# Reciprocals over 128x32 with a trip through memory, a new order on GpSimd, and routing half a tile later

### What is the reference?

```python
# x, ctx: (32, 64, 256) float32; 8 heads over the 64 channels, 8 channels a head
x = x + tanh(g_xattn) * xattn(layernorm(x), ctx, ctx, gamma)
x = x + tanh(g_ffn) * ffn(layernorm(x), ...)

def xattn(q, k, v, gamma):
    sm = softmax(einsum('bhdq,bhdl->bhql', qh, kh) / sqrt(8), axis=-1)
    return gamma * einsum('bhql,bhdl->bhdq', sm, vh)

def ffn(x, ...):                       # 16 experts, the best 4 of each token
    top_val, top_idx = top_k(x @ router_weight.T + router_bias, 4)
    # softmax of top_val, gated expert of width 256, weighted sum
```

### What was edited?

One row of denominators a pair is loaded, laid out over all partitions as 128x32, and inverted in one instruction. The result is stored to memory and read back twice, each pair's row repeated on eight partitions, as `rdb`, with which GpSimd multiplies. On GpSimd the residual, one step later than before, now comes near the start of a step, the four stores next, and then the rest. The router's work is about eleven places later; the eight best logits are written straight into `top`; VectorE's and ScalarE's parts of the normalizations and splittings move to later places in a step.

```diff
+    rden_dram = nc.dram_tensor("rden_dram", [NB * HEADS, L], F32, kind="Internal").ap()
...
-        den = work[:, 6656:7168].rearrange("p (s l) -> p s l", s=2)
+        rdb = work[:, 6656:6912]
+        den = work[:, 6912:6976].rearrange("p (s i) -> p s i", s=2)
...
-        LAST = NT + 5
+        LAST = NT + 6
...
+                sp.dma_start(den[:, r], raw[DH].rearrange("a (s i) -> a s i", s=DH)).then_inc(nd_in[r], 16)
                 for b in range(2):
-                    sp.dma_start(den[64 * b:64 * (b + 1), r], raw[DH:2 * DH, HEADS * b:HEADS * (b + 1)]).then_inc(nd_in[r], 16)
                     sp.dma_start(nat[64 * b:64 * (b + 1), r], raw[0:DH, HEADS * b:HEADS * (b + 1)]).then_inc(nd_in[r], 16)
+
+            def reciprocals_out(u):
+
+                sp.wait_ge(S["recip"], u + 1)
+                to = rden_dram[PAIRS * u:PAIRS * (u + 1)].rearrange("a (s i) -> (a s) i", s=DH)
+                sp.dma_start(to, den[:, u % 2]).then_inc(S["rd_out"], 16)
+
+            def reciprocals_in(u):
+
+                sp.wait_ge(S["rd_out"], 16 * (u + 1))
+                if u >= 1:
+                    sp.wait_ge(S["x1_ready"], u)
+                for b in range(2):
+                    src = rden_dram[PAIRS * u + HEADS * b:PAIRS * u + HEADS * (b + 1)].unsqueeze(0).to_broadcast([DH, HEADS, L])
+                    sp.dma_start(rdb[64 * b:64 * (b + 1)], src).then_inc(rdb_in, 16)
...
                     stack_load(t + 1, 1)
+                if s.on(3):
+                    reciprocals_out(t - 3)
...
                     sp.dma_start(wdn[:, t], down[t].rearrange("(c p) f -> p c f", p=P)).then_inc(S["w_in"], 16)
+                if s.on(3):
+                    reciprocals_in(t - 3)
...
# GpSimd, after the kr subtraction of tile t + 2
+                if s.on(4):
+
+                    u, uh, r = s.tile(4)
+                    pool.wait_ge(nd_in[r], 48 * (uh + 1))
+                    pool.wait_ge(rdb_in, 32 * (u + 1))
+                    link = chain(pool, S["x1_link"], 1, u)
+                    link(nc.gpsimd.tensor_tensor(nat[:, r], nat[:, r], rdb[:], ALU.mult))
+                    nc.gpsimd.tensor_tensor(xs[:, u], xs[:, u], nat[:, r], ALU.add).then_inc(S["x1_ready"], 1)
+                if s.on(6):
+                    scatter_rows(s)
+                if s.on(-2):
+                    u, uh, r = s.tile(-2)
                     rstd(rs1, u, r, S["var1"], S["rstd1"])
...
-                if s.on(5):
-                    scatter_rows(s)
-                if s.on(3):
-
-                    u, uh, r = s.tile(3)
-                    pool.wait_ge(nd_in[r], 64 * (uh + 1))
-                    pool.wait_ge(S["recip"], 2 * (u + 1))
-                    link = chain(pool, S["x1_link"], 1, u)
-                    link(nc.gpsimd.tensor_tensor(nat[:, r], nat[:, r], den[:, r], ALU.mult))
-                    nc.gpsimd.tensor_tensor(xs[:, u], xs[:, u], nat[:, r], ALU.add).then_inc(S["x1_ready"], 1)
...
# ScalarE: K2 from place 2 to 4, Q1 from 6 to 12, Q2 from 8 to 14; hT from place 11 of step u + 4 to 5 of u + 5
# VectorE: statistics of tile t + 2 from places 1-3 to 3-5, qf from 5 to 11;
#          of tile t - 4 from 4-6 to 6-8, pay from 8 to 13
-                        nc.vector.max(best[:], lg[:]).then_inc(S["route_link"], 1)
+                        nc.vector.max(top[:, u], lg[:]).then_inc(S["route_link"], 1)
...
-                        nc.vector.tensor_copy(top[:, bass.ds(u, 1)], best[:].unsqueeze(1))
...
-                    if s.on(3) and at in (10, 11):
+                    if s.on(3) and at == 12:
                         u, uh, r = s.tile(3)
-                        dve.wait_ge(nd_in[r], 64 * (uh + 1))
-                        mine = den[:, r, P * (at - 10):P * (at - 9)]
-                        nc.vector.reciprocal(mine, mine).then_inc(S["recip"], 1)
+                        dve.wait_ge(nd_in[r], 48 * (uh + 1))
+                        nc.vector.reciprocal(den[:, r], den[:, r]).then_inc(S["recip"], 1)
...
# TensorE: transposes of pay from place 10 of step u + 4 to 3 of u + 5, logits from 12 of u + 4 to 6 of u + 5,
#          ranks from place 4 to 14 of step u + 5; slots on VectorE from 5-7 of u + 5 to 0-2 of u + 6
```

More of the change, by code:

```diff
@@ L144, in flamingo_gated_kernel @@
         top = sb("top", [P, NT, 8], F32)
-        best = sb("best", [P, 8], F32)
         tidx = sb("tidx", [P, 8], U32)
@@ L185, in flamingo_gated_kernel @@
             v_T v_T_copied o_copied recip x1_ready x1_link stats2 stats2_link rstd2 h_ready h_T
-            h_T_copied logits route_link route1 ranks route2 scattered counts table_link tile_rows_ready tile_rows_T table_ready stacks_set minus_set half_set zpay_set late_link late_consts
+            h_T_copied logits route_link pick_ready route1 ranks route2 scattered counts table_link tile_rows_ready tile_rows_T table_ready stacks_set minus_set half_set zpay_set late_link late_consts
             x_T x_T_copied gu_ready act_T act_T_copied y_ready y_copied biased gate_ready sig_ready act_link
-            act_ready dest_ready wts_link wts_ready exp_w diag_ready summed fin_shared fin_ready zero_in x_in_next x_in_late setup_link sum_link""".split()
+            act_ready dest_ready wts_link wts_ready exp_w diag_ready summed fin_shared fin_ready rd_out zero_in x_in_next x_in_late setup_link sum_link""".split()
         S = {n: sem(n) for n in names}
@@ L193, in flamingo_gated_kernel @@
         o_out = sem("o_out")
+        rdb_in = sem("rdb_in")
         nd_in = [sem(f"nd_in{i}") for i in range(2)]
@@ L493, in scatter_rows @@
             def scatter_rows(s):
-                u, uh, r = s.tile(5)
+                u, uh, r = s.tile(6)
                 pool.wait_ge(S["route2"], u + 1)
@@ L579, in body @@
                                 nc.scalar.copy(parts[:, r, K1], ctx[:, u % 4]).then_inc(S["k1_ready"], 1)
-                            if at == 2:
+                            if at == 4:
                                 act_e.wait_ge(S["kr_ready"], u + 1)
                                 nc.scalar.copy(parts[:, r, K2], kr[:]).then_inc(S["k2_ready"], 1)
-                            if at == 6:
+                            if at == 12:
                                 act_e.wait_ge(S["q_ready"], u + 1)
                                 nc.scalar.copy(parts[:, r, Q1], qf[:]).then_inc(S["q1_ready"], 1)
-                            if at == 8:
+                            if at == 14:
                                 act_e.wait_ge(S["rem_ready"], u + 1)
@@ L619, in body @@
                             nc.scalar.copy(osb[:], PV[:]).then_inc(S["o_copied"], 1)
-                        if at == 11 and s.on(4):
-                            u = s.tile(4)[0]
+                        if at == 5 and s.on(5):
+                            u = s.tile(5)[0]
                             act_e.wait_ge(S["h_T"], u + 1)
@@ L676, in route @@
             def route(s, at):
[L679 to L682, removed]
+                u, uh, r = s.tile(5)
+                if s.on(5):
+                    done = 8 * u
+                    if at == 8:
                         dve.wait_ge(S["logits"], u + 1)
                         nc.vector.tensor_tensor(lg[:], RB[:, 0:E], br[:], ALU.add).then_inc(S["route_link"], 1)
-                    if at == 15:
+                    if at == 9:
                         dve.wait_ge(S["route_link"], done + 1)
-                        nc.vector.max(best[:], lg[:]).then_inc(S["route_link"], 1)
[L688 to L691, removed]
+                        nc.vector.max(top[:, u], lg[:]).then_inc(S["route_link"], 1)
+                    if at == 10:
                         dve.wait_ge(S["route_link"], done + 2)
-                        nc.vector.tensor_copy(top[:, bass.ds(u, 1)], best[:].unsqueeze(1))
-                        nc.vector.max_index(tidx[:], best[:], lg[:]).then_inc(S["route_link"], 1)
-                    if at == 1:
+                        nc.vector.max_index(tidx[:], top[:, u], lg[:]).then_inc(S["route_link"], 1)
+                    if at == 11:
                         dve.wait_ge(S["route_link"], done + 3)
@@ L698, in route @@
                                                 ALU.is_equal).then_inc(S["route_link"], 1)
-                    if at == 2:
+                    if at == 12:
                         dve.wait_ge(S["route_link"], done + 4)
                         with nc.allow_low_precision("counts up to 16"):
-                            nc.vector.tensor_reduce(pick[:, r], hot[:].rearrange("p k e -> p e k"), AX.X, ALU.add).then_inc(S["route_link"], 1)
+                            nc.vector.tensor_reduce(pick[:, r], hot[:].rearrange("p k e -> p e k"), AX.X, ALU.add).then_inc(S["pick_ready"], 1)
@@ L703, in route @@
                         nc.vector.tensor_tensor(tmp[:], hot[:], k_base, ALU.mult).then_inc(S["route_link"], 1)
-                    if at == 3:
-                        dve.wait_ge(S["route_link"], done + 6)
[L706 to L710, removed]
@@ L711, in route @@
```

(53 more changed lines are left out.)

### What does the profiler show before the change?

How to read it: one execution, slowest core, us unless ns; L and a number is a source line. 1 busy time by engine, 2 the same in 40 slices (tenths; PEclk the granted TensorE clock), 3 DMA queues, 4 the chain that set the end, 5 groups by cost and what they waited for, 6 DMA issues and landing times.

```text
span 587.5 us, 13121 instructions
## 1 busy us (share of the span) xinstructions
PE 481.0 (82%) x3248; PEld 239.0 (41%) x3249; DVE 467.1 (80%) x1271; ACT 279.6 (48%) x656; POOL 240.6 (41%) x334
## 2 busy tenths in 40 slices
PE   0558878877787778888416999999999999999985
PEld 0112222222232322332212466666666665666664
DVE  4767888999999998984354688787787777878778
ACT  2216875777777776767200333333333333333343
POOL 6622233666666665444542033333233323333330
PEclk9999997999999997999855799999999999999999
DMA  3298565666666665565653223222232222322597
GB/s 105 58 282 230 167 185 160 188 184 191 193 189 191 193 192 171 171 201 148 201 171 97 76 88 91 79 83 85 73 97 82 76 84 87 89 85 89 162 340 231
DMA packets 84465, 86.12 MB, mean 147 GB/s; under 512 B 11177, under 2 KB 74688, under 8 KB 84416
## 3 DMA queue, kind: packets, MB, share of 16 engines
q1 hardware_dynamic: 76464, 67.95, 40.3%
q0 software_dynamic: 6864, 17.32, 8.3%
q10 hardware_dynamic: 1088, 0.26, 0.2%
HBM read 46.68 MB, written 27.93 MB: 127 GB/s over the span
## 4 chain that ended last, share of the span: by engine, by line
PE 54%; DVE 22%; DMA 9%; issue 4%; SPq 3%; ACT 3%; POOL 3%; ACTq 1%; DVEq 0%; POOLq 0%
PE bank L1040 24%; PE bank L1060 12%; DVE mx L742 11%; PE bank L917 5%; PE bank L927 5%; DMA att_raw<-area 4%; PE bank L1051 3%; DVE work L792 3%; PE bank L1070 3%; DVE xs L889 3%; DMA work<-att_raw 2%; SPq L308 2%; ACT work L570 1%; DMA area<-in_ctx 1%; SPq L352 1%
## 5 line engine op out<-in xcount | busy, mean ns | idle before, releaser
L742 DVE TENSOR_REDUCE mx<-bank 128x2 f32<-128x512 f32 x256 | 170.3, 677 | 15.0 <-PE bank L934 13.5
L570 ACT ACTIVATE work<-bank 128x512 f32<-128x512 f32 x256 | 150.6, 602 | 64.8 <-PE bank L927 60.4
L1040 PE MATMUL bank<-wgu,work 128*128 x316 | 153.2, 608 | 2.0 <-ACT work L637 2.0
L545 POOL DMA_INDIRECT yd<-work,idxc x79 | 77.9, 986 | 179.1 <-DVE work L869 174.8
L927 PE MATMUL bank<-area 64*128 64x256 bf16 x512 | 101.2, 281 | 34.6 <-DVE mx L742 24.9
L934 PE MATMUL bank<-area 62*128 62x256 bf16 x512 | 108.3, 298 | 25.5 <-DMA area<-work 15.7
L917 PE MATMUL bank<-work 128*32 128x256 f32 x1024 | 84.8, 405 | 0.3
L1060 PE MATMUL bank<-wdn,work 128*128 x316 | 81.6, 381 | 1.6 <-ACT work L649 1.6
L637 ACT COPY work<-bank 128x256 f32<-128x256 f32 x79 | 29.4, 372 | 108.1 <-PE bank L1051 106.9
L858 DVE TENSOR_TENSOR work<-bank,area 128x512 f32<-128x512 f32 x79 | 54.6, 692 | 31.8 <-PE bank L1040 29.9
L927 PEld LDWEIGHTS bank<-area 64*128 64x128 bf16 x512 | 30.6, 95 | 120.5 <-ACT work L570 80.0
(11 more groups left out here) (146 smaller groups left out, 543.3 us busy)
## 6 DMA issues: line engine op xcount, KB each, us to landing
area<-work SPq DMA_DIRECT2D x192, 64.0 KB, 2.3
work<-xd SPq DMA_DIRECT2D x79, 136.0 KB, 2.1
wgu<-in_L_ffn_gate_up_proj SPq DMA_DIRECT2D x16, 512.0 KB, 4.3
wgu<-yd SPq DMA_DIRECT2D x15, 512.0 KB, 9.4
wdn<-in_L_ffn_down_proj SPq DMA_DIRECT2D x16, 256.0 KB, 5.3
att_raw<-area SPq DMA_DIRECT2D x16, 256.0 KB, 4.9
work<-att_raw SPq DMA_DIRECT2D x64, 64.0 KB
area<-_L_ffn_gate_up_proj_bias SPq DMA_DIRECT2D x8, 512.0 KB, 6.8
```

Source lines behind the costliest of these rows:

```text
L545: nc.gpsimd.indirect_dma_start(out=yd, out_offset=IndexOnAxis(idxc[:, x:x + 1], 0), in_=ysb[:, x], in_offset=None, bounds_check=TOPK * TOK ...
L570: nc.scalar.activation(prob[:, n % HEADS], ST[n % 2][:], ACT.Exp, scale=SCALE).then_inc(S["exp_ready"], 1)
L742: nc.vector.tensor_reduce(mx[:, t % 2, to:to + 2], S1[at % 2][:].rearrange("p (c l) -> p c l", c=2), AX.X, ALU.max).then_inc(S["max_ready" ...
L1040: ins = nc.tensor.matmul(GU[slot % 2][:], xT[:, slot % 2, c * P:(c + 1) * P], wgu[:, e, c], start=(c == 0), stop=(c == HC - 1))
```

### What were the times without the change?

| what | before |
|---|---|
| median of 3 runs, lowest and highest | 588.45 us, 587.95 to 594.34 us |
| profiled execution, its own time / span | 589.28 us / 587.5 us |
| busy in the span: PE, DVE, ACT, POOL | 82%, 80%, 48%, 41% |
| stretch 100 to 140 us: PE, DVE, ACT, POOL busy | 32.5, 39.9, 30.6, 26.0 us |
| stretch 180 to 220 us: PE, DVE, ACT, POOL busy | 31.5, 39.4, 29.5, 25.8 us |
| stretch 280 to 300 us: PE, DVE, ACT, POOL busy | 6.1, 7.9, 3.6, 9.2 us |
| stack transfers (64 KB), median from issue to landing | 2.3 us |

### What was predicted before the run?

The prediction took VectorE to set the pace in mid-attention, with the sync engine's queue nearly as full and using up the saving. It summed 588 us, +2 for the body and +4 for the drain to 594 us, range 577 to 604.

### Did it help?

New time over old: 1.0359, so slower.

| what | before | after |
|---|---|---|
| median (lowest to highest), same chip | 590.98 us (587.95 to 594.34) | 609.48 us (606.26 to 610.93) |
| ratio after to before, 95% interval | | 1.0359 (1.0313 to 1.0405) |
| profiled execution, its own time / span | 589.28 / 587.5 us | 609.01 / 607.2 us |
| first to last score reduction (body) | 19.3 to 260.4: 241.1 us | 18.9 to 266.2: 247.3 us |
| last score reduction to first expert product (drain) | to 320.2: 59.8 us | to 339.7: 73.5 us |

The kernel became slower by 3.6%. Of the 19.7 us between the spans, 6.2 lie in the body, 13.7 in the drain, none in the expert stage.

A forecast was written before the change was run, and what follows sets the result against it.

The forecast's parts named there:

- one narrow reciprocal of some 0.3 us a tile: VectorE in attention: one reciprocal over 128x32 replaces two over 128x128 of 0.94 us each, at about 0.3 us.
- 2 us for the body: Body of attention: a period of 15.0 to 15.7 us a tile over 13 steps gives about +2 us.
- VectorE's saving: Body of attention: VectorE does 2.1 us a tile less, at most 27 us over 13 steps; little expected to arrive.
- 4 us for the drain: Drain: a store, two more issues and a load add some 5 us, 1.4 us are saved: about +4 us.
- 1.1 us of slack a tile: Sync engine's queue in attention: it waited only 1.1 us a tile; 1.2 us more of issues use that up.
- The predicted period, 15.0 to 15.7 us: Body of attention: time per tile after the change, with the queue stopping for reciprocals and store; 15.2 us before.
- The strongest way to the other side: Queue issues long only from full rings: period falls 1.5 us in 13 steps, 573 us; faster by over 1%: chance 0.25.

### Why was the prediction wrong?

- **What it had right.** It said slower, with VectorE as what sets the pace before the change (147.7 of 151.5 us busy over ten steps), and with two wide reciprocals (1.88 us) and a copy (0.57 us) replaced by one narrow reciprocal of some 0.3 us a tile. That reciprocal takes 0.34 us, and VectorE was busy 14.0 us less over the ten steps. The time was outside the range all the same: 609.5 us, where 594 was forecast and 604 was the upper end.

- **The step that failed: it gave no price to the moves.** Beside the time before, the sum held two terms: 2 us for the body, where the sync engine's queue was to eat VectorE's saving, and 4 us for the drain, which were the trip's latency. Measured were 6.2 and 13.7 us. The new order on GpSimd and the later routing stood in it only as something that the queue might delay. They are the main cause of the measured outcome. With the wide reciprocals put back and the trip taken out, so that only order, places and later routing (and the copy that went) differ from the kernel before, it took 639.9 us against 589.2: 50.7 us slower, 39.9 of it in the body and 8.5 in the drain. The narrow reciprocals with their trip bring that down to 609.5 us, 30.4 less. So in this order the saving did arrive, and more was spent than it gave. Not all of the 30.4 us are VectorE's saved work: with filler products that hold TensorE's clock up in both kernels it is 618.9 against 605.7 us, 13.2 less. What the narrow reciprocals and the trip would have done in the old order was not run, so what the moves cost without the wide reciprocals beside them stays open.

- **How the moves cost the body.** In the kernel before, VectorE's extra instructions lay over the whole step, with the reciprocals alone in places 10 and 11. Now the second normalization's scaling, the splitting's scaling, the reciprocals and the router's instructions share places 8 to 14, and TensorE's transposes, logits and ScalarE's copies for them share places 1 to 6. VectorE, idle for 3.8 us in ten steps before, is idle for 21.7 (37 without the trip), waiting for scores. Part of that is TensorE's clock: it was 0.81 on average over ten steps of the kernel without the trip, and with filler products in places 11 to 14 it was 1.00 and the kernel took 618.9 us, 21.0 less. That part is shown. In the changed kernel itself, steps with the same work on VectorE took 16.3 to 16.8 us where part of them ran at half clock, and 14.8 to 15.4 at 1.00. The Trainium skill, page "TensorE: Matmul & The Clock Gate", section "HAM oscillation — how this bites in real kernels", tells of a kernel that waits after each short burst and starts the next burst at half clock each time. The trace agrees in part: the clock fell again and again in a loop with waits, but not in every step, and no single wait of TensorE in these ten steps was over 1.1 us. What is left at the full clock, 16.8 us of body in the kernel without the trip, I put down to the packed places and the fillers' own time, but that is argued and not shown: moving the router's transposes and logits one place later, or the ranks into the next step, only moved TensorE's waits (606.8 and 613.1 us).

- **The queue was the wrong suspect.** The prediction took 1.1 us of slack a tile as used up by 1.2 us more of issues. Over ten steps the queue's waits were 21.5 us in the changed kernel and 24.3 before, so it had about as much room as before; 18.3 of the 21.5 us it stood still because the reciprocals, its next entry, were not ready. And among TensorE's waits in these steps none was for a stack load. The predicted period, 15.0 to 15.7 us, held (155.4 us for ten steps), but by luck, since its reason did not: VectorE's reductions waited 19.8 us in 130, 17.0 of them for TensorE's scores, where they waited 2.5 before. The body lost 6.2 us and not 2.

- **The drain: the term of 4 us measured 13.7.** The trip was sized fairly: from the last reciprocal to the last indirect store it takes 13.4 us before, 20.4 with order and routing alone (the same in both kernels without the trip) and 23.4 with the trip too, so the trip is 3.0 us of it. The 7.0 us that were missing are GpSimd's stores and the later routing: four stores of an older tile stand between the last residual and the normalized rows, which wait until these have landed, and eight stores come at the end, 1.27 us apart. Putting the older tile's stores ahead of the residual won 1.5 us of it in the chain, and no difference in the time that the runs can tell (608.1 us). The other 3.9 us of the drain's loss lie before the last reciprocal's end (39.1 us from the last score reduction before, 43.0 after), and how they divide stays open. Three trips stand there one after the other on one queue, but the kernel without a trip took 40.8 us there, and 45.9 with filler products in the body; and TensorE's clock falls at different times (near 281 us in some profiles, near 290 in others). Storing the last tile's sums ahead of the trip, which one profile priced at 6.7 us, gave no difference that can be told either (606.5 us).

- **The strongest way to the other side**, a period shorter by 1.5 us, did not come: at the full clock a step of the changed kernel takes 14.8 to 15.4 us, 15.0 on average, as before. With fillers that hold the clock up the changed kernel took 605.7 us; its interval (1.0236 to 1.0391) overlaps that of the change (1.0313 to 1.0405), so fillers do not undo the 3.6%.

### What carries over to other kernels?

When a change both removes work and moves work, price the moves first, and test them by putting the removed work back and leaving the moves in. That run showed here that the moves cost 50.7 us beside the old reciprocals, of which the narrow ones won back 30.4, part of it through TensorE's clock. Why packed places cost so much in the body is my reading and not shown: with two score banks between TensorE and VectorE, time lost in one half of a step is not won back in the other. And look past the loop's end: the later residual, the stores behind it and the later routing cost 7.0 us behind the last reciprocal, where no reductions are left to hide them.

### What was unexpected of the hardware?

- TensorE's clock fell though no single wait of TensorE in the ten steps of the changed kernel was over 1.1 us, and it was busy for 125.9 of 155.4 us (by a trace that models matmuls' ends). Nine extra products a tile held it at 1.00, and 16 in the kernel without the trip were worth 21.0 us.
- A reciprocal over a quarter of the columns takes 0.34 us, not a quarter of 0.94 us (0.24).
- In the drain the clock fell about 10 us apart in profiles of kernels that differ little there, and the copy of the last sums ended 23.5 us after the last score reduction started in one, 29.6 to 31.2 in others where it fell earlier. A price read off one profile of that stretch, as the 6.7 us above, did not hold in the next.
